# Self attention: score products split into two 64-row tiles, exponentials over two heads

### What is the reference?

```python
qkv = x @ qkv_w.T + qkv_b
qkv = qkv.reshape(B, L, 3, H, D).transpose(2, 0, 3, 1, 4)
q, k, v = (qkv[0], qkv[1], qkv[2])
cos, sin = rope_cos_sin(L, D)
q = apply_rotary(q, cos, sin)
k = apply_rotary(k, cos, sin)
attn = jnp.einsum('bhqd,bhkd->bhqk', q, k) * scale
attn = jax.nn.softmax(attn, axis=-1)
out = jnp.einsum('bhqk,bhkd->bhqd', attn, v)
...
x = _layernorm(x + _L0_attn_ref(x, ...), axis=-1)
```

### Which lines change?

The score product of a head, before one product of 112 rows, is now two of 64-row tiles: the large parts with the two rows of the maximum (50 rows) and then the small parts (48 rows), added up in the same bank. Heads go by pairs, whose two products lie in different row halves: large of both, then small of both. Scores have four banks, as two pairs of heads, and ScalarE takes one exponential of 1024 elements for each pair. The products for the maxima keep their form but have a ring of three single banks, and VectorE reduces 512 elements at a time instead of 1024. The order in a step becomes: maxima pair, large of pair 0, large of pair 1, small of pair 0, small of pair 1, maxima pair, values. The rows between the halves are no longer multiplied; ones are set in 32 partitions of each half of k. The q tile is laid out by odd and even heads, and the rows of the maxima go to two places, so eight DMAs carry them instead of four.

```diff
...
@@ -51,19 +50,16 @@
 QK_LOAD = 16 * (4 * PARTS)
-ONES = 1.0 + 0x3F80 / 2.0 ** 23
-def main_rows(h):
-    return slice(64 * (h % 2), 64 * (h % 2) + KP)
-def clear_gaps(q, k):
-    gap = slice(32, 64)
-    return (q[gap].rearrange("p a h l -> p (a h l)").bitcast(F32),
-            k[gap].rearrange("p h l -> p (h l)").bitcast(F32))
+def main_rows(h, count=KP):
+    return slice(64 * (h % 2), 64 * (h % 2) + count)
+def rest_rows(h):
+    return slice(64 - 64 * (h % 2), 64 - 64 * (h % 2) + KP)
 def load_qk(sp, t, q, k, b, gl, done):
@@ -74,7 +70,7 @@
             first = 64 * (odd ^ (j >= MAIN)) + j % MAIN * D
             rows = slice(first, first + D)
             src = t["parts"][0, b, Q_STACK[j], heads, :].rearrange("(h d) (a l) -> d a h l", d=D, a=2)
-            sp.dma_start(q[rows, :, odd::2], src[:, :, odd::2]).then_inc(done, 16)
+            sp.dma_start(q[rows, odd].rearrange("d (a h) l -> d a h l", a=2), src[:, :, odd::2]).then_inc(done, 16)
             src = t["parts"][1, b, K_STACK[j], heads, :].rearrange("(h d) l -> d h l", d=D)
             sp.dma_start(k[rows, odd::2], src[:, odd::2]).then_inc(done, 16)
...
@@ -268,9 +264,8 @@
         @block.gpsimd
         def _(pool):
-            q_gap, k_gap = clear_gaps(u["q0"], u["k0"])
-            nc.gpsimd.memset(q_gap, 0.0).then_inc(k_ones_done, 1)
-            nc.gpsimd.memset(k_gap, ONES).then_inc(k_ones_done, 1)
+            for first in (32, 96):
+                nc.gpsimd.memset(u["k0"][first:first + 32], 1.0).then_inc(k_ones_done, 1)
             pool.wait_ge(k_ones_done, 2)
             with pool.Fori(0, NB) as b:
                 for m in range(4):
@@ -346,18 +341,17 @@
         k = [u["k0"]] + [sb(f"k{n}", [P, HG, L], BF16) for n in range(1, SLOTS)]
         v = [sb(f"v{n}", [P, KT, HG, VW], F32) for n in range(2)]
         probs = sb("probs", [P, 2, HG, HALF], F32)
-        parts_max = sb("parts_max", [P, 2, 2 * HG * 4], BF16)
+        parts_max = sb("parts_max", [P, 2, 2, 2, 2, 4], BF16)
         max_rows_t = sb("max_rows_t", [P, 2, 2 * HG * 4], BF16)
         sums = sb("sums", [P, 2, HALF], F32)
         all_sums = sb("all_sums", [P, NB - 1, H * L // P], F32)
-        scores = ps("scores", [P, 3, HALF])
-        for_max = ps("for_max", [P, 2, 2, HALF])
+        scores = ps("scores", [P, 2, 2, HALF])
+        for_max = ps("for_max", [P, 3, HALF])
         acc = ps("acc", [P, HALF])
         qk_in = [sem(f"qk_in{n}") for n in range(SLOTS)]
         v_in = [sem(f"v_in{n}") for n in range(2)]
-        q_gap_done = sem("q_gap_done")
-        k_gap_done = sem("k_gap_done")
+        k_ones_done = sem("k_ones_done")
         max_scores = sem("max_scores")
         max_taken = sem("max_taken")
         neg_done = sem("neg_done")
...
@@ -386,18 +381,14 @@
             for gl in range(NG):
                 body(NB - 1, gl, gl == NG - 1)
-        UNITS = 64
-        BATCH = NG * UNITS
+        UNITS = 32
+        MAXIMA = 64
         PAIRS = 32
-        MAX_ROWS_LOAD = 16 * 4
+        MAX_ROWS_LOAD = 16 * 8
         def after(b, gl, n=1):
             return b + (gl + n) // NG, (gl + n) % NG
-        def unit_before(b, w):
-            return BATCH * b + (w - 2 if w >= 3 else (0, -2, -1)[w])
         block = ctx.enter_context(nc.Block())
@@ -422,10 +413,12 @@
             def store_max_rows(b, gl, half):
                 sp.wait_ge(rows_done, 2 * (NG * b + gl) + half + 1)
-                for quad in range(4):
-                    dst = q[gl][MAX_ROW:MAX_ROW + 2, half].rearrange("s h (a g i) -> s (h a) g i", g=4, i=32)
-                    sp.dma_start(dst[:, :, quad], max_rows_t[32 * quad:32 * (quad + 1), half]
-                                 ).then_inc(max_in[half], 16)
+                for odd in range(2):
+                    first = main_rows(odd).stop
+                    dst = q[gl][first:first + 2, odd, 2 * half:2 * half + 2].rearrange("s h (a g i) -> s (h a) g i", g=4, i=32)
+                    for quad in range(4):
+                        at = 32 * quad + 16 * odd
+                        sp.dma_start(dst[:, :, quad], max_rows_t[at:at + 16, half]).then_inc(max_in[half], 16)
             def store_sums(b, gl, half):
...
@@ -494,24 +485,33 @@
                 if n == 0:
                     pe.wait_ge(qk_in[gl], QK_LOAD * (b + 1))
-                pe.wait_ge(max_taken, PAIRS * (NG * b + gl - 1) + n + 1)
+                first = 1 if (gl, n) == (0, 0) else 0
+                pe.wait_ge(max_taken, MAXIMA * (NG * b + gl - 1) + 2 * n - 1 + first + 2)
                 for odd in range(2):
                     h = 2 * pair + odd
                     rows = main_rows(h)
-                    mm = nc.tensor.matmul(for_max[:, n % 2, odd], q[gl][rows, half, h, tile * P:(tile + 1) * P],
+                    mm = nc.tensor.matmul(for_max[:, (MAXIMA * gl + 2 * n + odd) % 3],
+                                          q[gl][rows, odd, 2 * half + pair, tile * P:(tile + 1) * P],
                                           k[gl][rows, h, keys * HALF:(keys + 1) * HALF], start=True, stop=True)
-                mm.then_inc(max_scores, 1)
-            def form_scores(b, gl, w):
-                half, tile, h = w // 32, w // 4 % 8, w % 4
-                if w % 32 == 0:
+                    mm.then_inc(max_scores, 1)
+            def form_scores(b, gl, step, pair, rest):
+                half, tile, v = step // 8, step % 8, 2 * step + pair
+                if step % 8 == 0 and pair == 0 and not rest:
                     pe.wait_ge(max_in[half], MAX_ROWS_LOAD * (NG * b + gl + 1) + 1)
-                pe.wait_ge(exp_done, unit_before(b, UNITS * gl + w) + 3)
-                nc.tensor.matmul(scores[:, (UNITS * gl + w) % 3], k[gl][0:KT_ROWS, h, tile * P:(tile + 1) * P],
-                                 q[gl][0:KT_ROWS, half, h], start=True, stop=True).then_inc(scores_done, 1)
+                if rest:
+                    pe.wait_ge(main_done, UNITS * (NG * b + gl) + v + 1)
+                else:
+                    pe.wait_ge(exp_done, UNITS * (NG * b + gl) + v - 1 + 2)
+                for odd in range(2):
+                    h = 2 * pair + odd
+                    rows = rest_rows(h) if rest else main_rows(h, KM)
+                    mm = nc.tensor.matmul(scores[:, pair, odd], k[gl][rows, h, tile * P:(tile + 1) * P],
+                                          q[gl][rows, odd, 2 * half + pair], start=not rest, stop=rest)
+                mm.then_inc(scores_done if rest else main_done, 1)
             def values(b, gl, step):
                 half, tile = step // 8, step % 8
@@ -522,7 +522,7 @@
                     pe.wait_ge(acc_free, 2 * g + half + 1)
-                pe.wait_ge(exp_done, UNITS * g + 4 * step + 4 + 3)
+                pe.wait_ge(exp_done, UNITS * g + 2 * step + 2 + 2)
                 for h in range(HG):
                     mm = nc.tensor.matmul(acc[VW * h:VW * (h + 1)], v[gl % 2][:, tile, h],
                                           probs[:, step % 2, h], start=(tile == 0), stop=(tile == 7),
@@ -532,32 +532,29 @@
             def body(b, gl, last):
                 following = after(b, gl)
-                def score(step, h):
-                    w = 4 * step + h
-                    if w < UNITS:
-                        form_scores(b, gl, w)
-                    elif not last:
-                        form_scores(*following, w - UNITS)
                 for step in range(1, 17):
-                    score(step, 2)
-                    values(b, gl, step - 1)
                     if not last:
                         max_pair(*following, 2 * step - 2)
-                    score(step, 3)
-                    score(step + 1, 0)
+                    for rest in (False, True):
+                        for pair in range(2):
+                            if step < 16:
+                                form_scores(b, gl, step, pair, rest)
+                            elif not last:
+                                form_scores(*following, 0, pair, rest)
                     if not last:
                         max_pair(*following, 2 * step - 1)
-                    score(step + 1, 1)
-            for w in range(6):
-                form_scores(0, 0, w)
+                    values(b, gl, step - 1)
+            for rest in (False, True):
+                for pair in range(2):
+                    form_scores(0, 0, 0, pair, rest)
             every_group(pe, body)
         @block.gpsimd
         def _(pool):
             for n in range(1, SLOTS):
-                nc.gpsimd.memset(clear_gaps(q[n], k[n])[1], ONES).then_inc(k_gap_done, 1)
+                for first in (32, 96):
+                    nc.gpsimd.memset(k[n][first:first + 32], 1.0).then_inc(k_ones_done, 1)
             pool.wait_ge(projection_in, 96)
             nc.gpsimd.tensor_tensor(u["x"][:], u["x"][:], u["proj_b"][:].unsqueeze(1).to_broadcast([P, KT, C]),
@@ -569,16 +566,17 @@
             dve.sem_inc(max_taken, 2)
-            def take_max(b, gl, n):
+            def take_max(b, gl, m):
```

(60 more changed lines are left out.)

### What did one profiled run look like?

One profiled execution on the slowest core, in us unless ns is written; L12 is line 12 of the kernel. 1 busy time (PEld: TensorE's weight loads), 2 busy tenths in 40 slices (PEclk: granted clock), 3 DMA queues, 4 the chain that ended last, 5 costly groups with the idle time before them and its releaser, 6 DMA issues. The chain is left out here.

```text
span 1801.1 us, 23519 instructions
## 1 busy us (share of the span) xinstructions
PE 1428.4 (79%) x6730; PEld 624.5 (35%) x6730; DVE 1352.7 (75%) x1887; ACT 911.7 (51%) x1472; POOL 425.3 (24%) x361
## 2 busy tenths in 40 slices
PE   6977664999989998999999968887767766775532
PEld 4843310222212221222222236655445444453311
DVE  3356596788878886888888437779778987879667
ACT  2223210677767775777767822257325632661260
POOL 2033111000000000000010024444545554535345
PEclk9978765999999998999999989998889888988756
DMA  6546731222222222222220140030030000000000
GB/s 230 213 156 233 229 128 54 80 54 55 55 56 55 54 55 56 54 55 54 55 58 24 54 134 1 29 100 1 1 127 24 0 28 29 24 1 1 24 0 23
DMA packets 98329, 119.79 MB, mean 67 GB/s; under 512 B 17120, under 2 KB 75424, under 8 KB 96160
## 3 DMA queue, kind: packets, MB, share of 16 engines
q1 hardware_dynamic: 95648, 109.95, 20.4%
q10 hardware_dynamic: 2560, 8.39, 1.2%
HBM read 69.46 MB, written 40.17 MB: 61 GB/s over the span
## 5 line engine op out<-in xcount | busy, mean ns | idle before, releaser
L577 DVE TENSOR_REDUCE halves<-self_for_max 128x2 f32<-128x1024 f32 x480 | 565.8, 1220 | 114.6 <-PE self_for_max L501 114.0
L635 ACT ACTIVATE self_probs<-self_scores 128x512 f32<-128x512 f32 x1024 | 530.8, 604 | 215.9 <-PE self_scores L513 212.3
L527 PE MATMUL self_acc<-self_probs,self_v 128*32 128x512 f32 x2048 | 281.5, 615 | 2.7 <-issue 1.8
L513 PE MATMUL self_scores<-self_q,self_k 112*128 112x512 bf16 x768 | 239.0, 387 | 9.8 <-ACT self_probs L635 4.0
L1071 PE MATMUL tok_y_ps<-tok_vo,tok_pT 128*128 128x256 f32 x640 | 167.1, 423 | 43.7 <-DVE tok_rp L1345 41.8
L501 PE MATMUL self_for_max<-self_k,self_q 48*128 48x512 bf16 x768 | 151.8, 392 | 16.0 <-DMA self_k<-parts 12.7
L1071 PEld LDWEIGHTS tok_y_ps<-tok_vo,tok_pT 128*128 128x128 f32 x640 | 136.0, 216 | 76.1 <-DVE tok_rp L1345 37.3
L563 POOL TENSOR_TENSOR x<-x,proj_b 128x2048 f32<-128x2048 f32 x1 | 4.5, 4528 | 634.4 <-DMA x<-in_x 634.4
L1028 PE MATMUL tok_s_ps<-tok_qk,tok_rT 128*128 128x462 f32 (+1 forms) x384 | 142.0, 520 | 7.1 <-DVE tok_e L1369 5.0
L1057 PE MATMUL tok_t_ps<-ident,tok_e 128*128 128x128 f32 x320 | 55.0, 311 | 94.6 <-POOL tok_e L1272 60.4
L501 PEld LDWEIGHTS self_for_max<-self_k,self_q 48*128 48x128 bf16 x768 | 36.7, 92 | 265.4 <-issue 241.4
(11 more groups left out here) (154 smaller groups left out, 1947.1 us busy)
## 6 DMA issues: line engine op xcount, KB each, us to landing
parts<-qkv_part SPq DMA_DIRECT2D x48, 256.0 KB, 2.5
self_q<-parts SPq DMA_DIRECT2D x144, 64.0 KB, 2.7
self_k<-parts SPq DMA_DIRECT2D x144, 64.0 KB, 2.4
qkv_swapped<-qkv_plain ACTq DMA_DIRECT2D x32, 256.0 KB, 2.4
values<-qkv_v_ext SPq DMA_DIRECT2D x32, 256.0 KB, 2.7
self_v<-values SPq DMA_DIRECT2D x16, 512.0 KB, 4.7
cross_vo<-cm_vo_out SPq DMA_DIRECT2D x4, 1280.0 KB, 4.4
tok_vo<-cross_vo SPq DMA_DIRECT2D x4, 1280.0 KB, 8.5
```

The costliest lines, as they stand in the source:

```text
L513: nc.tensor.matmul(scores[:, (UNITS * gl + w) % 3], k[gl][0:KT_ROWS, h, tile * P:(tile + 1) * P], q[gl][0:KT_ROWS, half, h], start=True, s ...
L527: mm = nc.tensor.matmul(acc[VW * h:VW * (h + 1)], v[gl % 2][:, tile, h], probs[:, step % 2, h], start=(tile == 0), stop=(tile == 7), tile_ ...
L577: nc.vector.tensor_reduce(halves[:, half, first:first + 5:4, keys], for_max[:, n % 2], AX.X, ALU.max).then_inc(max_taken, 1)
L635: nc.scalar.activation(probs[:, step % 2, h], scores[:, (UNITS * gl + w) % 3], ACT.Exp, scale=float(D) ** -0.5).then_inc(exp_done, 1)
```

### How long did it take before?

| | before |
|---|---|
| median of 3 runs | 1799.62 us (1798.29 to 1812.07) |
| the profiled execution, its own time | 1803.14 us |
| its span in the trace | 1801.1 us |
| PE (TensorE matmul) busy | 1428.4 us, 79% |
| PEld (weight load) busy | 624.5 us, 35% |
| DVE (VectorE) busy | 1352.7 us, 75% |
| ACT (ScalarE) busy | 911.7 us, 51% |
| POOL (GpSimd) busy | 425.3 us, 24% |
| self attention stage | about 285 to 980 us of the span |
| L577, largest score, VectorE, 480 times | 565.8 us busy |
| L635, exponential, ScalarE, 1024 times | 530.8 us busy |
| L527, values, TensorE, 2048 instructions | 281.5 us busy |
| L513, scores, TensorE, 1024 times | 323.0 us busy |
| L501, for the maxima, TensorE, 960 times | 189.2 us busy |

### Faster or slower?

The kernel now needs 1.4% more time.

| | before | changed |
|---|---|---|
| median of 4 runs each | 1803.56 us (1798.29 to 1812.07) | 1831.47 us (1825.23 to 1834.98) |
| ratio | | 1.0141 (95%: 1.0108 to 1.0173) |
| span of the profiled execution | 1801.1 us | 1829.9 us |
| PE busy | 1428.4 us | 1392.5 us |
| DVE busy | 1352.7 us | 1407.6 us |

A forecast was written before the change was run, and what follows sets the result against it. The prediction took the closed chain between ScalarE and TensorE as the bound, at 2.70 us a step. Start 1800, step -5, sum copies +22, last group +8, start fills +5: 1830 us, range 1785 to 1875.

The forecast's parts named there:

- the chain between ScalarE and TensorE: In each step, 0.69 us of waiting plus 1.96 of exponentials: 2.65 to 2.75, taken as 2.70; -5 us over 256 steps.
- The gain of one tile height: In TensorE's step, products and maxima share one tile height; two or three of five gaps may go: about 2.45 us alone.
- The copy's size: Sum copy between the two exponentials, waiting for values products: about 1.0 us at each of 32 half groups, against 0.33: +22.
- The last group: The group without maxima stays on the ScalarE and TensorE chain at 2.65 us a step instead of about 2.2: +8 us.
- The start: Two wider fills of ones ahead of the loads at the start: +5 us.

### Why was the prediction right?

The forecast was 1830 us, 30 above the 1800 of the kernel before; measured were 1831.47 us, 27.9 above 1803.56, a ratio of 1.0141 (95%: 1.0108 to 1.0173, which is 19 to 31 us). The mechanism was right: the chain between ScalarE and TensorE, with the copy of the sums inside it. That the number agrees within 2 us is partly luck. Nearly all of the 30 us were forecast for the self attention stage, and in the profiled executions that stage grew by 19.6 us only; the other 9 us of their difference lie outside it and are scatter. Within the stage terms were off by a few microseconds each, in both directions.

**The main cause of the measured slowing is the place of the copy of the sums: between the two exponentials of its step, on a chain that has no slack.** ScalarE waits 0.36 us there for the values products and copies for 0.59, and everything behind it moves by 0.96 us at each half group, against 0.34 to 0.42 in the kernel before. With the copy moved behind the second exponential, and nothing else changed, the ratio fell from 1.0141 to 1.0054 and the self attention stage by 15.4 us of the 19.6 us that it had grown by. That is about half of the 31 us that 32 such delays make, since the step behind the copy then waited 0.34 us for VectorE, which was turning the maxima, and so a second limit came out.

**The chain between ScalarE and TensorE closes.** Said in advance: the large product of pair 1 waits for the last exponential of the step before, the small product of pair 0 stands behind it, so a step is 0.69 us plus two exponentials of 1.96 together, 2.65, or 2.75 with a slower semaphore, taken as 2.70 (-5 us). Measured: 0.79 + 1.94 = 2.73 us in the three batches of the loop, 0.71 + 1.94 = 2.65 in the batch written out; before it was 2.72, so the loop gained nothing and the last batch about 0.5 us in a half group. Of the 0.79 us, 0.05 lie between the exponential's end and the large products (601.54 us), 0.22 until the small products start (601.76), 0.39 is their duration, and 0.12 pass before ScalarE starts; that last term was put at 0.04. Of this 0.12 us, 0.08 went when ScalarE's two waits were swapped in the program: a register instruction of 35 ns for the second wait no longer ran between the arrival of the scores and the exponential. With half of VectorE's work for the maxima left out the step stayed at 2.73 us, which rules out that engine as the pace.

**The gain of one tile height came and was worth nothing.** Said in advance: two or three of TensorE's five gaps go, and it alone would need about 2.45 us. Measured: three gaps went, and 2.72 us less the 0.28 us hole before the large products of pair 1 is 2.44; no run had TensorE alone. The hole took it all back. With the small product of pair 0 put ahead of the large ones of pair 1 the hole went, but a wait of 0.22 us of the small product for its own large one came, and the step only fell to 2.71 us.

**The copy's size: +22 forecast (its own terms, 32 times 1.0 less 0.33, give 21), about +19 measured.** (Some of its 32 steps lie in the stretches of the terms below.) The step with the copy went from 3.06 or 3.14 us to 3.69, some 0.6 more each time, not 0.67. Two other changes hid part of it. In the kernel before, the last step of each of the first three batches took 3.40 us instead of 2.72: a ring of three banks does not divide the 256 score products of a batch, so its program lets the first product of a batch wait for the last exponential of the batch before:

```profile
492.43 0.39 PE L513 MATMUL self_scores<-q,k 112*128 112x512 bf16 x1 [0.69 <-ACT self_probs L635]
```

Two pairs of banks need no such wait, and the step is a plain one after. And in the batch written out the plain steps were shorter. So a half group in the loop grew by 0.46 us on average (22.28 to 22.75), one in the batch written out by 0.10.

**The last group: +8 forecast, +3.8 measured.** Said in advance: without maxima beside it, it stays on the chain at 2.65 us a step. It did, but the step of before was put at 2.2 us and was 2.40: 2.06 us of exponentials and 0.33 of waiting for scores.

**The start: +5 forecast for wider fills of ones, +6.1 measured to the first copy and 3.6 more in the next half group.** The fills took 3.50 us each instead of 1.80, and there were six instead of three. Written as float32 words they took 1.80 again, which gave back 2.4 us to the first copy. What the forecast left out are the eight DMAs for the rows of the maxima, whose issue took 5.4 us instead of 2.8 ahead of the loads of group 1. That this is the rest of the 6.1 us was not tried alone; with the short fills those loads still began 2.2 us later than before. The 3.6 us are in part scatter: the half group took 25.8 us before, and 27.6 to 29.4 in the changed kernel and its five variants.

**Not foreseen: -4.8 us at the two turns of the loop.** They took 30.50 and 32.68 us before, 29.51 and 28.88 after. No run was made on the cause, and it stays open.

### What carries over to other kernels?

When buffers are regrouped into fewer and larger ones, follow one buffer round all engines, with the order of each queue in it: a product that waits for nothing new can stand behind one that does. On such a closed chain every instruction in its middle has its full price, so look for what sits in the middle of it (here a 0.59 us copy) and move it to where the engine waits anyway. And an engine that is busy 93% of a stretch, as VectorE was here, need not be its pace: one run that leaves out half of its work tells. Last, where an instruction waits for two engines on such a chain, the order in which the program names the waits can cost 0.06 to 0.08 us each time.

### What did the runs show of the hardware?

- A fill by GpSimd goes by elements, not bytes: 32x4096 bfloat16 took 3.50 us, 32x2048 float32 words of the same bytes 1.80. The Trainium skill (VectorE: DVE Perf Modes, Zero memsets can be issued as uint32) says that a memset takes one cycle an element whatever the type; it speaks of VectorE, and the rows of GpSimd here go the same way.
- A small VectorE cast beside a GpSimd fill waited for it: 3.40 us beside a fill of 3.50, 1.70 beside one of 1.80, 0.17 with none, and it ended 0.03 us after the fill each time. A small subtraction of two tensors and a transpose on VectorE that ran beside the next fill took 0.17 and 0.21 us, as they do without one.
- TensorE, from 580 to 680 us, at a granted clock of 1.00: pairs of 64-row products in different row halves ran concurrently back to back: pairs started 0.22 to 0.23 us apart, whether large, small or for the maxima, with no gap between the kinds. A change to the full-height or 32-column tiles added about 0.09 us each time (0.31 to 0.32 instead of 0.22 to 0.23 us from start to start).
- A product that adds to the bank of the one before it and waits for its end started 0.45 us after it, against 0.22 us without such a wait.
- Of two waits ahead of one ScalarE instruction, the one named second cost 0.08 us more when its register instruction ran after the late signal (0.79 instead of 0.71 us idle), and 0.06 us more when it was itself the late one and stood in a separate semaphore instruction (0.77 instead of 0.71).
